# Where the spectral products and the idle matmuls stand, and the order of the expert loads

## The diff under test

The first spectral half leaves the last steps of layer 0's attention and stands in the routing gap, into `pt_ps`; ar and ai are kept where the spectral weights were. The second half leaves the gap and stands behind the experts, before 10 idle products (24 before). The 24 idle products ahead of the experts go. `prepare` is split into `turn_context`, ahead of the spectral products, and `project_keys`, behind them. The gathers no longer wait for M. The w1 load of tile t + 3 is issued ahead of the b2 load of tile t + 2 (before: w1 of t + 2, then b2 of t + 2). The expert results come back into w1's buffers.

```diff
-        Y0 = NJ // 2 * PAIR - NT * D
-        y_all = wide[:, Y0:Y0 + NT * D].rearrange("p (b j d) -> p b j d", b=B, d=D)
+        y_all = w1_sb[:, 0:NT * D].rearrange("p (b j d) -> p b j d", b=B, d=D)
...
-        arT = xn_sb[:, :, :]
-        aiT = qT_sb[:, :, :, :].rearrange("p b c n -> p b (c n)")
+        arT, aiT = wfr, wfi
...
             load_b2(0, 0)
             load_b2(1, 1)
 
+            load_w1_tile(2, 0)
+
             def turn(t, parity):
-                load_w1_tile(t + 2, parity)
+                if not isinstance(t, int) or t + 3 < MT:
+                    load_w1_tile(t + 3, 1 - parity)
                 load_b2(t + 2, parity)
...
-            def prepare(l):
+            def turn_context(l):
...
-                if l == 1:
-                    pe.wait_ge(ar_ev, 2)
...
+            def project_keys(l):
...
-                    pe.wait_ge(m_done, 1)
...
-                        i = nc.tensor.matmul(score_ps[:, part, oc * D:(oc + 1) * D], w[:, ic, oc * P:(oc + 1) * P],
+                        i = nc.tensor.matmul(pt_ps[:, part, oc * D:(oc + 1) * D], w[:, ic, oc * P:(oc + 1) * P],
...
-                    if l == 0 and isinstance(j, int) and 0 <= 4 * j + k - UNITS - 3 < 2 * DC:
-                        spectral((4 * j + k - UNITS - 3) // DC, (4 * j + k - UNITS - 3) % DC)
...
+                        if l == 1 and isinstance(j, int) and 4 * j + k == LAG_T:
+                            pe.wait_ge(m_ready, 1)
...
-            prepare(0)
+            turn_context(0)
+            project_keys(0)
             attend(0)
...
+            turn_context(1)
             pe.wait_ge(L[0]["pt_ev"], UNITS)
-            pe.wait_ge(ar_ev, 2)
-            for oc in range(DC):
-                n = 0
-                for w, f in ((arT, dft[0]), (aiT, dft[2])):
...
-            i.then_inc(m_done, 1)
-            prepare(1)
+            for part in range(2):
+                for oc in range(DC):
+                    spectral(part, oc)
+            project_keys(1)
...
             i.then_inc(route_done, 1)
+            pe.wait_ge(ar_ev, 2)
             prepare_values(1, 1)
-            pe.wait_ge(m_ready, 1)
             prepare_values(1, 0)
...
-            keep_warm(24)
 
             def turn_xs(t, parity):
...
             outputs(MT - 1, (MT - 1) % 2, expert(MT - 1))
-            keep_warm(24)
+            for oc in range(DC):
+                n = 0
+                for w, f in ((arT, dft[0]), (aiT, dft[2])):
...
+            i.then_inc(m_done, 1)
+            keep_warm(10)
             attend(1)
...
-                    if l == 0 and isinstance(j, int) and 4 * j + k == UNITS + 8:
-                        act.wait_ge(ar_done, 2 * DC)
-                        copy(arT.rearrange("p b n -> p (b n)"), score_ps[:, 0, :], ar_ev)
-                        copy(aiT.rearrange("p b n -> p (b n)"), score_ps[:, 1, :], ar_ev)
...
-            act.wait_ge(m_done, 1)
-            nc.scalar.activation(m_sb[:, :, :].rearrange("p c n -> p (c n)"), pt_ps[:, 0, :], ACT.Copy,
-                                 scale=1.0 / D).then_inc(m_ready, 1)
             keep_context(1)
+            act.wait_ge(ar_done, 2 * DC)
+            copy(arT.rearrange("p b n -> p (b n)"), pt_ps[:, 0, :], ar_ev)
+            copy(aiT.rearrange("p b n -> p (b n)"), pt_ps[:, 1, :], ar_ev)
...
             expert_turns(act, turn)
+            act.wait_ge(m_done, 1)
+            nc.scalar.activation(m_sb[:, :, :].rearrange("p c n -> p (c n)"), pt_ps[:, 0, :], ACT.Copy,
+                                 scale=1.0 / D).then_inc(m_ready, 1)
             attend(1)
...
-            pool.wait_ge(m_done, 1)
             for t in range(4):
                 gather(t)
```

More of the change, by code:

```diff
@@ L411, in _ @@
         def _(pe):
-            def prepare(l):
+            def turn_context(l):
                 s = L[l]
-                wk = wkT if l == 0 else wk1
                 pe.wait_ge(ctx_in if l == 0 else ctx1_in, 16)
-                if l == 1:
-                    pe.wait_ge(ar_ev, 2)
                 for c in range(DC):
@@ L424, in prepare @@
                 t.then_inc(s["ctx_T"], 1)
+            def project_keys(l):
+                s = L[l]
+                wk = wkT if l == 0 else wk1
                 pe.wait_ge(s["ctx_ev"], 1)
@@ L696, in _ @@
             outputs(MT - 1, (MT - 1) % 2, expert(MT - 1))
-            keep_warm(24)
+            for oc in range(DC):
+                n = 0
+                for w, f in ((arT, dft[0]), (aiT, dft[2])):
+                    for ic in range(DC):
+                        i = nc.tensor.matmul(pt_ps[:, 0, oc * D:(oc + 1) * D], w[:, ic, oc * P:(oc + 1) * P],
+                                             f[:, ic, :], start=(n == 0), stop=(n == 2 * DC - 1))
+                        n += 1
+            i.then_inc(m_done, 1)
+            keep_warm(10)
             attend(1)
```

## The computation

```python
x = x + tanh(g_xattn[0]) * L0_xattn(layernorm(x), ctx, bias)      # 16 heads, additive bias, causal mask
x = x + tanh(g_ffn[0])   * L0_ffn(layernorm(x))                   # 8 experts, top 1: relu(x w1[e] + b1[e]) w2[e] + b2[e]
x = x + tanh(g_xattn[1]) * L1_xattn(layernorm(x), ctx)            # 16 heads, no bias, no mask
x = x + tanh(g_ffn[1])   * L1_ffn(layernorm(x))                   # real(ifft(fft(x) @ w_freq)) + bias
```

## Baseline

| | |
|---|---|
| median of 3 runs | 560.76 us |
| the profiled execution | 557.4 us, span 555.6 us |
| busy, share of the span | PE 495.3 us (89%), DVE 296.1 (53%), ACT 202.2 (36%), POOL 219.7 (40%) |
| TensorE's granted clock, mean | 0.975 |
| granted clock at 160-164, 164-168, 168-172, 172-176 us | 0.51, 0.63, 1.00, 1.00 |
| granted clock at 176-180, 180-184, 184-188 us | 0.65, 0.50, 1.00 |
| granted clock at 400-404, 404-408, 408-412, 412-416 us | 0.81, 0.50, 0.50, 0.50 |
| expert loop | 204.3 to 388.7 us |

### Profiler output for the unedited kernel

One profiled execution on the slowest core, in us unless ns is written; L12 is line 12 of the kernel. 1 busy time (PEld: TensorE's weight loads), 2 busy tenths in 40 slices (PEclk: granted clock), 3 DMA queues, 4 the chain that ended last, 5 costly groups with the idle time before them and its releaser, 6 DMA issues.

```text
span 555.6 us, 10857 instructions
## 1 busy us (share of the span) xinstructions
PE 495.3 (89%) x3357; PEld 437.7 (79%) x3358; DVE 296.1 (53%) x687; ACT 202.2 (36%) x485; POOL 219.7 (40%) x302
## 2 busy tenths in 40 slices
PE   1879999999997999988988999998879999999984
PEld 1757888888776889987888988897769888889873
DVE  0567998898633804411212111211378988898744
ACT  2125556556421112211211221120147756656631
POOL 4399989989510102322222222211321433333222
PEclk9999999999978899999999999999959999999999
DMA  7999505044151235546545545650400000000001
GB/s 196 275 320 298 163 21 171 9 128 137 52 165 62 76 124 181 172 164 203 189 153 178 203 151 176 196 185 34 160 1 0 2 21 16 13 19 20 10 21 38
DMA packets 50809, 65.34 MB, mean 118 GB/s; under 512 B 4926, under 2 KB 42298, under 8 KB 50778
## 3 DMA queue, kind: packets, MB, share of 16 engines
q1 hardware_dynamic: 44954, 56.09, 32.0%
q0 software_dynamic: 2416, 6.43, 3.6%
q10 hardware_dynamic: 3408, 2.44, 1.4%
HBM read 57.73 MB, written 7.21 MB: 117 GB/s over the span
## 4 chain that ended last, share of the span: by engine, by line
PE 63%; DMA 12%; DVE 9%; issue 5%; SPq 3%; POOL 3%; ACT 3%; DVEq 1%; ACTq 0%; POOLq 0%
PE o_ps L678 9%; DMA w_sb<-in_L_ffn_w_dram 9%; PE o_ps L577 9%; PE pt_ps L667 8%; PE in_ps L478 5%; PE pt_ps L545 5%; PE out_ps L563 5%; PE out_ps L645 4%; PE out_ps L555 3%; PE score_ps L667 3%; PE score_ps L521 3%; DMA wide<-in_fside_Bx16xSxS_dram 2%; PE score_ps L517 2%; PE out_ps L534 2%; PE score_ps L459 2%
## 5 line engine op out<-in xcount | busy, mean ns | idle before, releaser
L678 PE MATMUL o_ps<-wide,hT 128*128 x368 | 83.3, 379 | 0.8 <-DVE ys_sb L1311 0.8
L577 PEld LDWEIGHTS o_ps<-vblk,pt_sb 124*128 124x128 f32 x640 | 79.5, 193 | 1.5
L577 PE MATMUL o_ps<-vblk,pt_sb 124*128 124x51 f32 x640 | 78.4, 270 | 0.0
L678 PEld LDWEIGHTS o_ps<-wide,hT 128*128 128x128 f32 x368 | 68.1, 190 | 9.5 <-issue 1.2
L759 ACT ACTIVATE s_sb<-s_sb 128x616 f32<-128x616 f32 x64 | 45.9, 717 | 42.4 <-POOL s_sb L915 40.3
L850 POOL DMA_INDIRECT xn_sb<-normed_x,row_u x23 | 22.4, 974 | 87.2 <-PE in_ps L653 69.3
L856 POOL DMA_INDIRECT expert_y<-ys_sb,row_u x23 | 23.3, 1011 | 84.9 <-DVE ys_sb L1311 84.9
L703 ACT ACTIVATE pt_sb<-pt_ps 124x640 f32<-124x640 f32 x64 | 44.6, 697 | 23.2 <-PE pt_ps L545 22.9
L667 PEld LDWEIGHTS pt_ps<-xnT_sb,w_sb 128*128 128x128 f32 x352 | 40.1, 192 | 14.7 <-DMA w_sb<-in_L_ffn_w_dram 13.4
L667 PE MATMUL pt_ps<-xnT_sb,w_sb 128*128 128x128 f32 x352 | 42.2, 278 | 10.5 <-DMA w_sb<-in_L_ffn_w_dram 9.9
L545 PE MATMUL pt_ps<-cst,s_sb 128*124 128x128 f32 x320 | 46.8, 278 | 1.8 <-ACT pt_sb L703 1.8
(11 more groups left out here) (168 smaller groups left out, 855.1 us busy)
## 6 DMA issues: line engine op xcount, KB each, us to landing
w_sb<-in_L_ffn_w_dram SPq DMA_DIRECT2D x23, 1024.0 KB, 6.2
wide<-in_fside_Bx16xSxS_dram SPq DMA_DIRECT2D x8, 1232.0 KB, 12.1
wide<-in_L_ffn_w_dram SPq DMA_DIRECT2D x8, 1024.0 KB, 7.0
wide<-expert_y SPq DMA_DIRECT2D x8, 256.0 KB, 3.9
out_dram<-x_sb SPq DMA_DIRECT2D x16, 128.0 KB, 1.9
b2t_sb<-in_L_ffn_b_dram SPq DMA_DIRECT2D x12, 128.0 KB, 2.9
b2s_sb<-in_L_ffn_b_dram SPq DMA_DIRECT2D x11, 128.0 KB, 2.9
x_sb<-in_x_dram SPq DMA_DIRECT2D x4, 256.0 KB, 8.9
```

What stands on the lines that cost most here:

```text
L577: t = nc.tensor.matmul(o_ps[:, b, at:at + WH * HV], pt_sb[0:TW, kv % 2, w * P:(w + 1) * P], vblk[0:TW, b, w, c, :, :].rearrange("p h e -> ...
L678: i = nc.tensor.matmul(o_ps[:, 0, 0:D], hT_sb[parity][:, f, :], w2_sb[:, bass.ds(e * (FC * D) + f * D, D)], start=(f == 0), stop=(f == FC ...
```

## Forecast, written ahead of the run

The prediction took TensorE to bound the kernel in layer 0's tail with the routing gap, the expert loop and the hand-over. It summed 5.5 + 6.5 + 13 + 1 = 26 us, so 535 us, range 529 to 543.

## Timing with the edit

Faster: a run takes 4.3% less time than it did.

The kernel takes 535.92 us (median of 4 runs, 533.17 to 537.57) against 560.69 us before (median of 4, 554.85 to 561.93): a ratio of 0.9573 (95% interval 0.9492 to 0.9654), or 24.8 us between the medians. The profiled execution took 534.62 us with a span of 532.8 us; before it was 557.4 and 555.6, so the two traces have 22.8 us to explain.

The account below looks back on a forecast made before the run.

Parts of the forecast that it names:

- the main mechanism: Expert loop: the next w1 load no longer queues behind a bias load waiting for VectorE, so w1 waits should vanish, 13 us.
- Layer 0's tail: Tail of layer 0's attention: without four spectral groups, 9.5 us together in the chain of waits, 5.5 us is won.
- The routing gap without its idle products: Ahead of the experts: 24 idle products cost 10.39 us; the first expert then waits for rows and w1, net 6.5 us.
- The sixteen spectral products: Routing gap: beside VectorE's routing chain, starting at low clock, they end about 2 us after it is ready for the token table.
- the way to the slower side: Low clock into the expert loop and w1 loads colliding with gathers and scatters: 563 us; chance of slower 0.03.
- The expert loop: Tile pairs in the expert loop: waits for w1 vanish, about 9 pairs at 1.5 us, 13 us.
- The hand-over: Behind the experts: second spectral half and ten idle products fill 7.8 us in place of 10.4; 1 us is won.
- the low clock into the loop: Slower side: without the idle products TensorE's clock stays at 1.2 GHz into the expert loop; part of the 563 us case.
- the collision of the w1 loads with a gather: Slower side: w1 loads, two in flight, collide with gathers and scatters; pairs stay at 16.3 us or longer, 563 us.

## Review

### Why the prediction was right, and which terms were off

Forecast were 535 us (529 to 543) and a sum of 26 us; measured were 535.92 us and 24.8. The total and the main mechanism were right, but two terms of the sum were mis-sized, one each way (4.1 us too much, 3.0 too little), and one stage, 2.7 us to the slower side, was not in it. That the median came within 1 us of the forecast is in part luck.

The main cause of the measured outcome is the order of the expert loads. Put alone into the kernel before, it brought the time to 0.9752 of what it was (0.9679 to 0.9824), 13.8 us less; with the old order put back alone into the kernel after, the time was 554.64 us, 0.9890 of the kernel before, with the loop 16.9 us longer. The mechanism is as forecast. SyncE issues its loads in program order, and a wait of one holds all behind it. With w1 behind the bias load, the w1 load of tile 5 left 5.8 us after its buffer was free, since the bias load waited for VectorE; with w1 ahead, 0.2 us. The Trainium skill, "Trainium Architecture — The Big Picture", section "Inside one NeuronCore", says that each engine has its own instruction stream and that the engines meet only through semaphores; the trace agrees, as SyncE's queue stood waiting for VectorE with w1 loads behind it, six times and 33.7 us in total from 189 to 260 us before the change.

1. *Layer 0's tail, 5.5 us expected:* 5.7 measured (first routing product at 172.93 us instead of 178.62). Right in this trace, though 9.5 us of products left the chain: the small steps between the engines, with the granted clock at 0.54 and 0.50 (1.2 GHz) from 164 to 172 us, took the difference. The hit is in part luck: with the old load order put back, which leaves this stage's code as it is, the first routing product came at 176.39 us, only 2.2 us sooner than before.
2. *The routing gap without its idle products, 6.5 us expected:* mis-sized. The first expert tile started 4.43 us sooner relative to the routing, and its products then ran 2.02 us longer, so 2.4 us were won. The sixteen spectral products went as forecast: the token table's product started 1.6 us after VectorE's last piece for it. Two things were not in the term, though the prediction named both as the way to the slower side. The first gathered rows took 6.9 us to land, as the first w1 load had left 1.5 us ahead of the gather and the second beside it, with two bias loads next; with the second w1 load and those bias loads held until the rows were in, they took 4.2 us and the second expert tile started 3.7 us sooner. The Trainium skill, "DMA: Bandwidth & Descriptors", section "Issuing engines are not separate DMA queues", says that transfers of all issuing engines run on the same 16 DMA engines and interleave; the trace agrees, with those engines fully busy (1.00) and moving 386 GB/s from 188 to 192 us, while the rows were awaited. And with TensorE standing for 3.8 us the granted clock was 0.50 from 192 to 196 us (1.2 GHz) when tile 0 began.
3. *The expert loop, 13 us expected:* mis-sized, 16.0 measured. The forecast took nine pairs at 1.5 us, the wait that the trace names in one of them. The nine pairs from tile 3 to tile 21 lost (368.53 - 223.57) - (345.77 - 215.36) = 14.55 us, 1.6 a pair, and the tiles after them 1.3 more. The named waits for w1 add up to 9.9 us only: the whole period against the undisturbed one, not the named wait, was the right row.
4. *The hand-over, 1 us expected:* 1.44 measured. Right; layer 1's first normalised rows had been there 1.5 us before TensorE's product on them began (397.41 and 398.92 us), where the forecast read 1.2. With 24 idle products kept behind the second half it would have been a loss: in the kernel with the product moves alone this stage took 13.81 us instead of 10.36.
5. *Layer 1's attention, not in the sum:* 2.7 us longer in the profiled execution, with the same instructions. All of it arose in the last 14 us: one product group starts at 519.18 us, and its counterpart before at 544.81, 25.6 us apart as 19 us earlier (500.42 and 526.05), but the ends are 22.8 us apart. The last 17 us ran at a clock of 0.93, 0.73 and 0.58 (below), those of the trace before at 1.00.

Of the way that was named to the slower side, the low clock into the loop came true on one tile, 2 us, and the collision of the w1 loads with a gather on the first one, 2.7 us; the pairs of tiles did not stay at 16.3 us but fell to 14.49.

The three parts don't stand alone. Moving the products alone made the kernel slower, by a factor of 1.0112 (1.0069 to 1.0156), and leaving out the first idle products alone gave 0.9938 (0.9899 to 0.9977). With the old load order put back into the kernel after, so that the moves and both cuts of idle products were left, the factor was 0.9890 (0.9856 to 0.9925). The moves pay because idle products go with them: the filling products take the place of the idle ones. No run took out the 14 idle products behind the experts by themselves.

TensorE's windows at the end of the trace after (window: length, busy us and instructions of PE, PEld, DVE, ACT, POOL, granted clock, DMA share, GB/s):

```profile
515.00:520.00 5.00, 3.56 (x21) 2.79 (x20) 2.79 (x7) 1.01 (x3) 1.43 (x3) 0.93 0.08 28
520.00:525.00 5.00, 3.51 (x10) 2.18 (x9) 1.39 (x4) 0.39 (x1) 0.59 (x2) 0.73 0.06 18
525.00:532.00 7.00, 3.55 (x10) 1.84 (x8) 1.73 (x3) 0.38 (x1) 1.56 (x3) 0.58 0.13 45
```

and the same stretch ahead of the end before:

```profile
538.00:543.00 5.00, 3.80 (x22) 3.12 (x22) 2.10 (x5) 0.84 (x4) 0.53 (x1) 1.00 0.01 2
543.00:548.00 5.00, 2.62 (x12) 1.84 (x12) 2.55 (x7) 0.98 (x3) 1.44 (x3) 1.00 0.08 26
548.00:555.00 7.00, 2.87 (x12) 1.56 (x10) 1.93 (x5) 0.77 (x2) 2.16 (x4) 1.00 0.16 56
```

The clock, the figure behind POOL's count, fell in the one and not in the other, though the instructions are the same: the product group at 519.18 us took 1.90 us, its counterpart before 1.10. That it falls by chance of the execution rather than by the change is likely, not shown: of the seven traces, three kept this stage at 156.7 to 156.9 us (among them one of the changed kernel with the second w1 load held back), and four had 158.1 to 159.8, with changed and unchanged orders in both groups.

### What to carry to other kernels

In a queue that issues in program order, put the load whose buffer comes free first ahead of the one that waits for another engine, and check it by the distance from "buffer free" to "load issued": here 5.8 us of it on a load went with 16 us over 23 tiles. Size such a term by the period of the loop against its undisturbed period, not by the wait that the trace names. When filling work moves into a gap, take out the idle work that stood there in the same step, and look at what small transfer now ends the gap: here the loads issued beside it made it 2.7 us later.

### What the hardware showed that was not expected

- A short stand of TensorE can cost the clock, and a longer one need not. With the second w1 load held back, TensorE waited 1.16 us for the first expert rows and 0.56 us more behind its next product; the granted clock was then 0.50 from 191 to 194 us, and tile 0 took 5.46 us. In the loop before the change, a wait of 1.98 us left it at 1.00.
- Layer 0's tail is the same code in the kernel after and in that with only the old load order put back, and took 3.5 us longer in the latter's trace, where the clock was 0.50 from 160 to 164 us, against 1.00 in the trace after, which fell to 0.54 from 164 to 168. So the moment of the fall can move between executions of the same code. The Trainium skill, "TensorE: Matmul & The Clock Gate", section "What's actually happening", says that the number of slow products at a kernel's start differs from run to run of one kernel. What differs between these two traces, by 3.5 us, is a fall in mid-kernel; the starts of runs were not compared here.
